# Moving three small buffers behind the output projection's weights, and one early sum matmul two chunks later, in a Mamba-2 layer

## The chip, the cores and the metric

The kernel runs on one core of a Trainium2 chip. The metric is the device time of one execution in microseconds (us), start of the program to its end. A profiled execution also has a span, from its first to its last recorded instruction, and all clock readings in the rows count from the start of that span.

## The reference

The layer takes x of shape (2, 512, 512), 1024 tokens in all, and returns x plus a Mamba-2 block plus a small feed-forward block, both applied to the layer-normed x. Cut to what matters here:

```python
y = (Y_diag + Y_off).reshape(b, L, H, P) + D_res       # the scan, 8192 channels per token
xg = scan_out * silu(gate)
xr = xg.reshape(b, L, G, INTER // G)                   # G = 8 groups of 1024 channels
xr = xr * rsqrt(mean(xr * xr, axis=-1, keepdims=True) + EPS)
normed = xr.reshape(b, L, INTER) * norm_weight
return normed @ out_proj_w.T                           # 8192 -> 512
```

The change lies in the last four lines: a norm over each of 8 groups of channels, then the output projection.

## The kernel before

The program has four stages. The last one, the output projection, follows the scan, whose results it reads back from DRAM (`gated_dram`). It runs over 8 groups of 1024 channels (j = 0 to 7) and, in each, over 8 chunks of 128 tokens, so 64 chunks n = 0 to 63. One chunk is 8 products of 128 channels by 128 tokens with 128 channels by 512 outputs (i = 0 to 7), and each product is three matmuls (`mm3`, L60 to L62), because both sides are split into a high and a low part: 24 matmuls a chunk, 192 a group. The stationary side is a token chunk, `g_hi` or `g_lo`. The moving side, 512 columns long, is the weight: groups with even j use `o_hi0` and `o_lo0`, which lie in the memory of `x_hi` and `x_lo` and carry these names in the rows; groups with odd j use buffers of their own, `o_hi1` and `o_lo1`, shown as `o_hi` and `o_lo`.

The group norm needs one factor per token, which is applied when a chunk's sum leaves PSUM. For each four chunks (h = n // 4) the following happens:

- ScalarE copies the chunk to `g_hi` (L1185) and squares it into `g_sq` (L1187). Its copy for chunk n waits until TensorE has finished chunk n - 4.
- VectorE subtracts to get `g_lo` (L1278), adds the squares up (L1209 to L1212), and after the fourth chunk turns and reduces them into `g_fold` (`fold`, L1218 and L1221).
- TensorE multiplies `g_fold` by the constant `same` into `sum_bank` (L1314). It does so in the middle of chunk 1, 5, 9 and so on, between i = 3 and i = 4.
- VectorE takes the mean (`mean`, L1230 to L1233) in its round of the chunk after next, ScalarE the root (L1173), VectorE the inverse (`inverse`, L1240 to L1243).
- `finish` (L1252) scales the chunk's sum in PSUM and adds it to `acc`; it follows five chunks behind, and signals `added`. There are four banks of PSUM for chunks, so TensorE starts chunk n only when chunk n - 4 is `added`.

Beside that, ScalarE and VectorE prepare one eighth of the next group's weights in each round (`weights_hi` L1168, `weights_lo` L1258). All waits are semaphores written by hand, and each engine works through its own list in the order of the code.

Buffers are laid out in SBUF in the order in which the code asks for them, each start being rounded up to 32 bytes. In the program before, `o_hi1` starts at byte 165984 of each partition and `o_lo1` at 182368, both 32 bytes past a multiple of 64. `x_hi` (1472), `x_lo` (17856), `g_hi` and `g_lo` start at multiples of 64. In stage one the moving weights `fw_hi` (129504) and `fw_lo` (137696) start 32 bytes past a multiple of 64, too.

Of the kernel before, what the change touches and what calls it, by code (L numbers as in the profile page):

```python
# [26 lines left out]
P = 128  # L27
# [11 lines left out]
CH = 128  # L39
NC = SEQ // CH  # L40
# [3 lines left out]
KG = TILES // RG  # L44
# [10 lines left out]
SQ = 32  # L55


def mm3(pe, out, a_hi, a_lo, b_hi, b_lo, first, last):

    pe.matmul(out, a_hi, b_hi, start=first, stop=False)  # L60
    pe.matmul(out, a_hi, b_lo, start=False, stop=False)  # L61
    return pe.matmul(out, a_lo, b_hi, start=False, stop=last)  # L62


def layer_kernel(nc, x, w_pairs, w_dt, params, dt_bias, a_log, norm_w, w_out,
# [6 lines left out]
    with ExitStack() as top:  # L72
# [3 lines left out]
        def sem(name):  # L76
            return sems.enter_context(nc.semaphore(name))

        def alloc(stack):
            def sb(name, shape, dt=F32):  # L80
                return stack.enter_context(nc.sbuf_tensor(name, shape, dt))

            def pb(name, shape, dt=F32):
                return stack.enter_context(nc.psum_tensor(name, shape, dt))

            return sb, pb
# [3 lines left out]
        sb, _ = alloc(top)  # L90
# [16 lines left out]
        s4 = {n: sem("b4_" + n) for n in ("hi", "sq", "lo", "red", "turned", "fold", "sum_full", "ms", "root", "rs", "out_full", "added",  # L107
                                          "o_hi", "o_lo", "nw")}
# [4 lines left out]
        def at4(n):  # L113

            return n + (1 + LEND)

        def lend4(eng, *owned):
            for n in owned:
                eng.sem_inc(s4[n], LEND)  # L119

        with ExitStack() as front:
            sb, _ = alloc(front)
# [11 lines left out]
            dtr = sb("dtr", [P, TC, HEADS])  # L134
            cs_tok = sb("cs_tok", [P, TC, HEADS])
            _, pb = alloc(front)
            bank = pb("bank", [P, 8, SEQ])
            par_bc = lambda z, g: par[:, (PAR_B if z else PAR_C) + g]
# [31 lines left out]
            sb, _ = alloc(one)  # L170
# [23 lines left out]
            sb, _ = alloc(front)  # L194
# [5 lines left out]
            sb, _ = alloc(two)  # L200
# [533 lines left out]
            with ExitStack() as three:  # L734
                sb, _ = alloc(three)
# [326 lines left out]
        with ExitStack() as four:  # L1062
            sb, pb = alloc(four)
# [5 lines left out]
            g_sq = sb("g_sq", [P, 2, KG, CH])  # L1069
            g_red = sb("g_red", [P, NC, CH])  # L1070
            g_turn = sb("g_turn", [P, NC, CH // SQ, SQ])
            g_fold = sb("g_fold", [P, NC * (CH // SQ)])
            same = sb("same", [P, P])
            own = sb("own", [P, CH // SQ])
            picked = sb("picked", [P, NC, CH // SQ])
            o_hi = [o_hi0, sb("o_hi1", [P, KG, HID], F32R)]
            o_lo = [o_lo0, sb("o_lo1", [P, KG, HID], F32R)]
            rms = sb("rms", [P, 2, 4, NC])
            out_bank = pb("out_bank", [P, OB, HID])
            sum_bank = pb("sum_bank", [P, 2, HID])  # L1080

            g_loaded = [sem(f"g_loaded{b}") for b in range(BATCH)]
            acc_loaded, ready4, out_stored, chain4 = sem("acc_loaded"), sem("ready4"), sem("out_stored"), sem("chain4")
# [72 lines left out]
            MASKS = 2 * (CH // SQ) + 3  # L1156
# [140 lines left out]
            @block.tensor  # L1297
            def _(pe):
                lend4(pe, "sum_full", "out_full")

                for n in range(RG * TC):
                    j, c, k = n // TC, n % TC, (n // TC) % 2
                    if c == 0:
                        pe.wait_ge(s4["o_lo"], at4(LATE - 1 if j == 0 else j * KG + (KG - 1)))
                    pe.wait_ge(s4["lo"], at4(n))
                    pe.wait_ge(s4["added"], at4(n - OB))
                    for i in range(KG):
                        if i == KG // 2 and n % NC == 1:
                            h = n // NC
                            if h == 0:  # L1310
                                pe.wait_ge(ready4, MASKS)
                            pe.wait_ge(s4["fold"], at4(h))
                            pe.wait_ge(s4["ms"], at4(h - 2))
                            pe.matmul(sum_bank[:, h % 2, 0:NC * (CH // SQ)], same[:], g_fold[:], start=True, stop=True).then_inc(s4["sum_full"], 1)  # L1314
                        if n == 0 and i >= LATE:
                            pe.wait_ge(s4["o_lo"], at4(i))
                        last = mm3(pe, out_bank[:, n % OB], g_hi[:, c % GB, i], g_lo[:, c % GB, i],
                                   o_hi[k][:, i], o_lo[k][:, i], i == 0, i == KG - 1)
                    last.then_inc(s4["out_full"], 1)
# [58 lines left out]
```

## Time and profile before

| | us |
|---|---|
| median of three runs | 1614.15 |
| lowest and highest | 1610.81, 1614.93 |
| the profiled execution, its own time | 1615.27 |
| its span | 1613.6 |
| TensorE busy in it | 1589.5 |
| the output projection's matmuls, first to last start | 1243.41 to 1609.88 |

The span and what lies around it (1.7 us) make the execution's own time. Sums over rows are made against 1615.27; the runs' median is 1.12 lower.

### The profile page before, as it was taken

What the parts mean: (1) busy time and instruction counts of PE and PEld (TensorE: products, weight loads), DVE (VectorE), ACT (ScalarE), POOL (GpSimd) and SP (SyncE); (2) the same over time, 40 slices, a digit from 0 to 9 for tenths busy, and PEclk for the clock granted to TensorE, in tenths of its full rate; (3) what the DMA queues carried; (4) which work ended last, traced back from release to release, by engine and by line L of the source; (5) the groups of instructions that cost most, each with busy time, mean ns of one, the idle gap of its engine ahead of it and who ended that gap; (6) DMA issues with size and microseconds to landing.
All of it is one profiled execution on the core that took longest, in us unless ns stands there. A gap on an engine that the chain in (4) does not pass through costs nothing. (4 is left out here: it accounts for less than half of the span.)

```text
span 1613.6 us, 28358 instructions
## 1 busy us (share of the span) xinstructions
PE 1589.5 (99%) x10364; PEld 1341.6 (83%) x10364; DVE 1167.3 (72%) x1991; ACT 1196.2 (74%) x2300; POOL 824.3 (51%) x506
## 2 busy tenths in 40 slices
PE   8999999999999999999999999999998899999999
PEld 7788788888888888888888888888886788888887
DVE  6877667676776777676766767676767878787784
ACT  4675688888888888888888888888888445444441
POOL 2253377676767677776767677776767000000000
PEclk9999999999999999999999999999999999999999
DMA  3022345555454645455464645455566644334411
GB/s 127 27 91 66 118 158 193 167 174 187 157 203 149 204 151 191 169 171 189 158 202 149 206 149 193 167 174 186 158 218 226 235 157 139 122 131 157 157 53 53
DMA packets 125897, 253.40 MB, mean 157 GB/s; under 512 B 8768, under 2 KB 44736, under 8 KB 123584
## 3 DMA queue, kind: packets, MB, share of 16 engines
q1 hardware_dynamic: 125760, 251.59, 46.2%
q8 instruction: 84, 1.38, 0.3%
q14 instruction: 53, 0.43, 0.1%
HBM read 212.76 MB, written 38.80 MB: 156 GB/s over the span
## 5 line engine op out<-in xcount | busy, mean ns | idle before, releaser
L60 PE MATMUL bank<-x_hi,w_hi 128*128 128x512 f32 x1152 | 461.8, 401 | 0.0
L62 PE MATMUL bank<-x_hi,w_lo 128*128 128x512 f32 x1152 | 449.4, 390 | 0.0
L61 PE MATMUL bank<-x_lo,w_hi 128*128 128x512 f32 x1152 | 448.3, 389 | 0.0
L261 DVE SCALAR_TENSOR_TENSOR hs<-bank,par,hs 128x511 f32<-128x511 f32 (+2 forms) x384 | 287.0, 747 | 175.4 <-ACT hs L253 166.3
L886 ACT ACTIVATE em<-rows,cs_tok 128x128 f32<-128x128 f32 x1024 | 311.9, 389 | 3.3 <-DMA rows<-cs_rows 3.3
L1036 POOL TENSOR_TENSOR cg<-grow,c_ch 128x768 f32<-128x768 f32 x128 | 295.8, 2335 | 3.6 <-DMA grow<-cs_grow 3.6
L158 POOL TENSOR_TENSOR w_lo<-w_raw,w_hi 128x1024 fp32r<-128x1024 f32 x73 | 224.5, 3075 | 104.5 <-ACT w_hi L154 104.5
L62 PEld LDWEIGHTS bank<-x_hi,w_lo 128*128 128x128 f32 x1152 | 216.2, 188 | 46.3
L61 PEld LDWEIGHTS bank<-x_lo,w_hi 128*128 128x128 f32 x1152 | 216.9, 188 | 40.7 <-issue 0.5
L60 PEld LDWEIGHTS bank<-x_hi,w_hi 128*128 128x128 f32 x1152 | 216.7, 188 | 40.3 <-issue 0.5
L1027 POOL TENSOR_TENSOR xw<-xd,to_end 128x384 f32<-128x384 f32 x128 | 104.1, 835 | 258.6 <-DVE xd L954 258.6
L963 DVE TENSOR_TENSOR em<-em,cb 128x1024 f32<-128x1024 f32 x128 | 188.5, 1472 | 1.1 <-ACT em L892 1.1
L1185 ACT ACTIVATE g_hi<-g_raw 128x1024 fp32r<-128x1024 f32 x62 | 65.8, 1061 | 165.7 <-PE out_bank L62 159.6
L852 PE MATMUL bank<-em,xd 128*64 128x128 f32 x2048 | 180.6, 276 | 2.0 <-POOL cg L1036 1.8
L253 ACT ACTIVATE hs<-bank,par 128x512 f32<-128x512 f32 x128 | 99.0, 773 | 112.6 <-PE bank L62 112.6
L986 DVE SCALAR_TENSOR_TENSOR yg<-hs,par,bank 128x512 f32<-128x512 f32 x128 | 95.3, 747 | 117.8 <-PE bank L856 64.8
L1044 POOL TENSOR_TENSOR yg<-yg,gate 128x512 f32<-128x512 f32 x128 | 164.9, 1310 | 1.6 <-DVE yg L986 1.6
L856 PE MATMUL bank<-cg,prev 128*64 128x128 f32 x1536 | 149.4, 273 | 0.0
L852 PEld LDWEIGHTS bank<-em,xd 128*64 128x64 f32 x2048 | 121.7, 137 | 25.1 <-issue 24.6
L892 ACT ACTIVATE em<-em 128x1024 f32<-128x1024 f32 x128 | 135.0, 1054 | 0.0
L977 DVE SCALAR_TENSOR_TENSOR prev<-prev,whole,bank 128x64 f32<-128x64 f32 x512 | 115.2, 277 | 17.2 <-ACT prev L898 12.2
L1278 DVE TENSOR_TENSOR g_lo<-g_raw,g_hi 128x1024 fp32r<-128x1024 f32 x62 | 76.0, 1225 | 61.4 <-ACT g_hi L1185 60.7
(177 smaller groups left out, 2653.2 us busy)
## 6 DMA issues: line engine op xcount, KB each, us to landing
rows<-cs_rows SPq DMA_DIRECT2D x128, 512.0 KB, 5.5
grow<-cs_grow SPq DMA_DIRECT2D x128, 384.0 KB, 7.1
w_raw<-w_pairs SPq DMA_DIRECT2D x73, 512.0 KB, 5.2
gated<-yg SPq DMA_DIRECT2D x128, 256.0 KB, 6.2
g_raw<-gated SPq DMA_DIRECT2D x15, 2048.0 KB, 8.2
cb<-w_out SPq DMA_DIRECT2D x16, 1024.0 KB, 5.1
cb<-x SPq DMA_DIRECT2D x4, 512.0 KB, 5.2
x_plus_ffn<-m_sb SPq DMA_DIRECT2D x8, 256.0 KB, 2.0
```

The costliest lines, as they stand in the source:

```text
L60: pe.matmul(out, a_hi, b_hi, start=first, stop=False)
L61: pe.matmul(out, a_hi, b_lo, start=False, stop=False)
L62: return pe.matmul(out, a_lo, b_hi, start=False, stop=last)
L158: pool.tensor_tensor(w_lo[:, slot], w_raw[:], w_hi[:, slot].bitcast(F32), ALU.subtract).then_inc(ring["lo"], 1)
L261: dve.scalar_tensor_tensor(dst[:, back:], bank[:, 0:SEQ - back], now[:, TAPS - 1 - back:TAPS - back], dst[:, back:], ALU.mult, ALU.add).th ...
L852: last = pe.matmul(y_bank[b][bass.ts(h, HD), c], xd[:, b, c, bass.ts(h, HD)], em[:, b, h, c], start=True, stop=c == 0)
L856: last = pe.matmul(y_bank[b][bass.ts(h, HD), c], prev[:, b, c - 1, bass.ts(h, HD)], cg[:, b, h, c - 1], start=False, stop=True)
L886: act.activation(em[:, b, h, c], rows[:, b, h, bass.ts(c, CH)], ACT.Relu, scale=-1.0, bias=cs_at(t, b, c, h)).then_inc(s[DROPS[b]], 1)
L892: act.activation(em[:, b], em[:, b], ACT.Exp, scale=-1.0).then_inc(s["exp_done"], 1)
L963: dve.tensor_tensor(em[:, b].rearrange("p h c l -> p h (c l)"), em[:, b].rearrange("p h c l -> p h (c l)"), cb[:, b, q:q + 1].rearrange("p ...
L1036: pool.tensor_tensor(cg[:, b].rearrange("p h c l -> p h (c l)"), grow[:, b], c_ch[:, t % G, b:b + 1].rearrange("p b c l -> p b (c l)").to_ ...
L1044: pool.tensor_tensor(yg[:, b], yg[:, b], gate[:, t % 2, b], ALU.mult).then_inc(s["gated"], 1)
```

## The change

Three small buffers, `g_fold` (64 bytes a partition), `own` (16) and `picked` (64), are asked for after `rms` instead of ahead of `same`, `o_hi1` and `o_lo1`. With the rounding, 160 bytes go from in front of `o_hi1`: it now starts at byte 165824 and `o_lo1` at 182208, both multiples of 64. The other buffers that matmuls of this stage read keep a multiple of 64. And the sum matmul for h = 0 stands in front of chunk 3 instead of in the middle of chunk 1; those for h = 1 to 15 stay in the middle of chunk 4h + 1.

```diff
             g_turn = sb("g_turn", [P, NC, CH // SQ, SQ])
-            g_fold = sb("g_fold", [P, NC * (CH // SQ)])
             same = sb("same", [P, P])
-            own = sb("own", [P, CH // SQ])
-            picked = sb("picked", [P, NC, CH // SQ])
             o_hi = [o_hi0, sb("o_hi1", [P, KG, HID], F32R)]
             o_lo = [o_lo0, sb("o_lo1", [P, KG, HID], F32R)]
             rms = sb("rms", [P, 2, 4, NC])
+            g_fold = sb("g_fold", [P, NC * (CH // SQ)])
+            own = sb("own", [P, CH // SQ])
+            picked = sb("picked", [P, NC, CH // SQ])
...
+                def total(h):
+
+                    if h == 0:
+                        pe.wait_ge(ready4, MASKS)
+                    pe.wait_ge(s4["fold"], at4(h))
+                    pe.wait_ge(s4["ms"], at4(h - 2))
+                    pe.matmul(sum_bank[:, h % 2, 0:NC * (CH // SQ)], same[:], g_fold[:], start=True, stop=True).then_inc(s4["sum_full"], 1)
+
                 for n in range(RG * TC):
...
                     pe.wait_ge(s4["lo"], at4(n))
                     pe.wait_ge(s4["added"], at4(n - OB))
+                    if n == NC - 1:
+                        total(0)
                     for i in range(KG):
-                        if i == KG // 2 and n % NC == 1:
-                            h = n // NC
-                            if h == 0:
-                                pe.wait_ge(ready4, MASKS)
-                            pe.wait_ge(s4["fold"], at4(h))
-                            pe.wait_ge(s4["ms"], at4(h - 2))
-                            pe.matmul(sum_bank[:, h % 2, 0:NC * (CH // SQ)], same[:], g_fold[:], start=True, stop=True).then_inc(s4["sum_full"], 1)
+                        if i == KG // 2 and n > NC and n % NC == 1:
+                            total(n // NC)
```

TensorE's list in the middle of chunk 1, before the change:

```order
5100 L60 MATMUL out_bank<-x_hi,g_hi 128x512
5101 L61 MATMUL out_bank<-x_lo,g_hi 128x512
5102 L62 MATMUL out_bank<-x_hi,g_lo 128x512
5103 L1314 MATMUL sum_bank<-g_fold,same 128x16 [waits b4_ms,b4_fold,ready4]
5104 L60 MATMUL out_bank<-x_hi,g_hi 128x512
5105 L61 MATMUL out_bank<-x_lo,g_hi 128x512
```

After the change the matmul is gone from there, and TensorE's list shows it at the front of chunk 3 (L1307 is its line in the new text):

```order
5137 L61 MATMUL out_bank<-x_lo,g_hi 128x512
5138 L62 MATMUL out_bank<-x_hi,g_lo 128x512
5139 L1307 MATMUL sum_bank<-g_fold,same 128x16 [waits b4_fold,ready4,b4_ms,b4_added,b4_lo]
5140 L60 MATMUL out_bank<-x_hi,g_hi 128x512
5141 L61 MATMUL out_bank<-x_lo,g_hi 128x512
```

The second half of chunk 1 and the whole of chunk 2, 36 matmuls, now stand ahead of it. The next wait in TensorE's list after that, in the changed program, is that of chunk 4 for a free bank and its own data:

```order
5162 L61 MATMUL out_bank<-x_lo,g_hi 128x512
5163 L62 MATMUL out_bank<-x_hi,g_lo 128x512
5164 L60 MATMUL out_bank<-x_hi,g_hi 128x512 [waits b4_added,b4_lo]
5165 L61 MATMUL out_bank<-x_lo,g_hi 128x512
5166 L62 MATMUL out_bank<-x_hi,g_lo 128x512
```

That wait stood there before as well. The lists of VectorE, ScalarE and SyncE in this stage have the same instructions in the same order.

## Rows read from the trace of the kernel before

**Rows 1.** The profile page: busy time, share of the span, instructions.

```profile
PE 1589.5 (99%) x10364; PEld 1341.6 (83%) x10364; DVE 1167.3 (72%) x1991; ACT 1196.2 (74%) x2300; POOL 824.3 (51%) x506
```

**Rows 2.** Busy time by stretch (PE, PEld, DVE, ACT, POOL), granted clock, DMA.

```profile
1300.00:1340.00 40.00, 40.00 (x174) 32.28 (x173) 32.22 (x62) 18.78 (x23) 0.00 (x0) 1.00 0.37 131
```

**Rows 3.** Timeline, TensorE: starts of four groups, last matmul; columns start us, length us.

```profile
1296.26 0.40 PE L60 MATMUL out_bank<-o_hi,g_hi 128*128 128x512 f32 x1
...
1341.68 0.40 PE L60 MATMUL out_bank<-x_hi,g_hi 128*128 128x512 f32 x1
...
1385.74 0.40 PE L60 MATMUL out_bank<-o_hi,g_hi 128*128 128x512 f32 x1
...
1564.70 0.40 PE L60 MATMUL out_bank<-o_hi,g_hi 128*128 128x512 f32 x1
...
1609.88 0.39 PE L62 MATMUL out_bank<-o_hi,g_lo 128*128 128x512 f32 x1
```

**Rows 4.** Timeline, TensorE in stage one: two rows, ten matmuls apart.

```profile
44.31 0.39 PE L61 MATMUL bank<-fw_lo,x_hi 128*128 128x512 f32 x1
...
46.65 0.40 PE L62 MATMUL bank<-fw_hi,x_lo 128*128 128x512 f32 x1
```

**Rows 5.** Timeline, TensorE, chunks 1 to 4: the wait, then starts of chunks.

```profile
1252.91 0.39 PE L62 MATMUL out_bank<-x_hi,g_lo 128*128 128x512 f32 x1
1257.35 0.58 PE L1314 MATMUL sum_bank<-g_fold,same 128*128 128x16 f32 x2 [4.04 <-issue]
1257.76 0.77 PE L60 MATMUL out_bank<-x_hi,g_hi 128*128 128x512 f32 x1
...
1274.23 0.39 PE L60 MATMUL out_bank<-x_hi,g_hi 128*128 128x512 f32 x1
```

**Rows 6.** Timeline, VectorE, its rounds for chunks 3 to 7.

```profile
1256.56 0.69 DVE L1221 TENSOR_REDUCE g_fold<-g_turn 128x16 f32<-128x512 f32 x1
...
1263.27 0.75 DVE L1258 SCALAR_TENSOR_TENSOR o_lo<-cb,nw_now,o_hi 128x512 fp32r<-128x512 f32 x1
1264.36 1.23 DVE L1278 TENSOR_TENSOR g_lo<-g_raw,g_hi 128x1024 fp32r<-128x1024 f32 x1 [0.34 <-ACT g_hi L1185]
...
1267.44 0.75 DVE L1258 SCALAR_TENSOR_TENSOR o_lo<-cb,nw_now,o_hi 128x512 fp32r<-128x512 f32 x1
1268.11 0.17 DVE L1240 RECIPROCAL rms<-rms 128x4 f32<-128x4 f32 x1
...
1268.91 0.75 DVE L1252 SCALAR_TENSOR_TENSOR acc<-out_bank,rms,acc 128x512 f32<-128x512 f32 x1
...
1275.53 1.23 DVE L1278 TENSOR_TENSOR g_lo<-g_raw,g_hi 128x1024 fp32r<-128x1024 f32 x1 [1.50 <-ACT g_hi L1185]
...
1278.92 0.69 DVE L1221 TENSOR_REDUCE g_fold<-g_turn 128x16 f32<-128x512 f32 x1
...
1280.18 0.74 DVE L1252 SCALAR_TENSOR_TENSOR acc<-out_bank,rms,acc 128x512 f32<-128x512 f32 x1
```

**Rows 7.** Timeline, ScalarE, its rounds for chunks 4 and 5.

```profile
1259.65 1.06 ACT L1185 ACTIVATE g_hi<-g_raw 128x1024 fp32r<-128x1024 f32 x1 [4.64 <-DMA g_raw<-gated]
...
1261.56 0.71 ACT L1168 ACTIVATE o_hi<-cb,nw_now 128x512 fp32r<-128x512 f32 x1
1263.27 1.06 ACT L1185 ACTIVATE g_hi<-g_raw 128x1024 fp32r<-128x1024 f32 x1 [0.99 <-PE out_bank L62]
```

**Rows 8.** Timeline, TensorE: two earlier waits of about 2 us.

```profile
13.53 2.91 PE L622 MATMUL bank<-ident,xn 128*128 128x128 f32 x16 [2.11 <-DVE xn L536]
...
183.19 1.07 PE L832 MATMUL bank<-ident,hs 128*128 128x128 f32 x8 [2.18 <-PEq L731]
```

**Rows 9.** Stretches behind waits, columns as in rows 2.

```profile
14.20:17.60 3.40, 3.40 (x16) 3.07 (x15) 3.30 (x7) 2.34 (x4) 0.00 (x0) 0.53 0.58 231
...
183.20:186.60 3.40, 3.40 (x19) 2.96 (x20) 1.36 (x3) 1.43 (x2) 1.01 (x2) 1.00 0.63 126
...
1260.00:1263.50 3.50, 3.50 (x10) 2.68 (x9) 2.69 (x5) 2.50 (x4) 0.00 (x0) 0.50 1.00 384
```

## The prediction, written before the changed kernel ran

> **What bounds the kernel now.** The busy times come first. TensorE is busy for 1589.5 of 1613.6 us [rows 1]. In the output projection a stretch of 40 us holds 40 us of matmuls at the full clock (1.00), and VectorE is busy for 32 of them [rows 2]. So once this stage runs, its end is set by how fast TensorE gets through its list. Two things can move the end: the pace of the matmuls, and stretches in which TensorE waits or runs slowly.
>
> The pace is read from starts in the timeline, not from the mean durations: these are modelled and read 0.39 to 0.40 us for every matmul at full clock. The group from 1296.26 to 1341.68, which reads `o_hi` and `o_lo`, takes 45.42 us. The next, which reads `x_hi` and `x_lo`, takes 44.06 us, to 1385.74 [rows 3]. Both have 192 matmuls and two sum matmuls. The last group, with `o_hi` again, starts at 1564.70; its last matmul starts at 1609.88, so with one more step of about 0.23 us it takes 45.41. The difference is 1.36 us a group, or 7.1 ns a matmul.
>
> The timeline of the stage's first 30 us shows one long wait. The last matmul ahead of it starts at 1252.91. The sum matmul starts only at 1257.35, since it needs `g_fold`, whose row begins at 1256.56 and ends at 1257.25 [rows 5, 6]. Behind the wait the granted clock is half: 0.50 from 1260.00 to 1263.50 [rows 9], the level of 1.2 GHz, and a matmul's row is 0.77 us long there against 0.39 [rows 5]. Chunk 4 starts at 1274.23 [rows 5].
>
> **First part: the buffers.** Why do the two kinds of group differ by 7.1 ns a matmul? Instructions, shapes and stationary operands are the same, and the other engines do the same for either kind. What differs is where the moving operand lies: `x_hi` and `x_lo` start at multiples of 64 bytes, `o_hi1` and `o_lo1` 32 bytes off. A second place speaks for it. In stage one the moving `fw_hi` and `fw_lo` start 32 bytes off as well, and ten matmuls take 46.65 - 44.31 = 2.34 us there, 0.234 each [rows 4]. An `o` group comes to 0.2337 (45.42 less about 0.55 for its two sum matmuls, over 192) and an `x` group, in the same way, to 0.2266 [rows 3]. The 0.55 is an estimate: from its start to the next one the sum matmul took 0.41 us at half clock (1257.35 to 1257.76) [rows 5], and I put two thirds of that, 0.27, at full clock. After the change `o_hi1` and `o_lo1` lie as `x_hi` and `x_lo` do, so I give the `o` groups the `x` pace. Four groups of 1.36 us make **5.44 us**. The bounds are 0, if position is not the cause, and 5.44: no row shows a faster pace than the `x` groups'. I take the upper end, since both pairs of rows agree with it. What could eat it up is another engine that can't follow, but the `x` groups already run at this pace, with the same work on VectorE and ScalarE. The three small buffers cost nothing at their new place: their operations are those of before, and behind the first four chunks TensorE never waits for them.
>
> A rule of the Trainium skill speaks against this part. The page "TensorE: Matmul & The Clock Gate", section "Back-to-back issue gap", gives the gap between matmuls at full clock as the columns over 2.4 GHz plus about 2.5 ns, so it depends on the columns alone: 216 ns for 512 in every group. By that rule this part is worth 0. The rows, at 0.227 and 0.234 us for equal shapes, don't agree with it, and the sum goes by the rows.
>
> **Second part: the sum matmul.** Where the wait was, TensorE now goes on. From 1253.14 (one step after 1252.91) it has 12 matmuls of chunk 1, 24 of chunk 2, the sum matmul and 24 of chunk 3 ahead of chunk 4: 60 times 0.2267 us and about 0.27 for the sum matmul. The data are there: `g_fold` ends at 1257.25, and the sum matmul's turn comes at 1253.14 + 36 x 0.2267 = 1261.30, so it waits for nothing, with 4 us to spare. Chunk 3 then ends at 1253.14 + 13.60 + 0.27 = 1267.01. Before, chunk 4 started at 1274.23. That is 7.22 us earlier: 4.2 of wait and 3.0 from the half clock behind it. VectorE reads the sum only behind the `g_lo` that starts at 1264.36 [rows 6], so putting it later costs nothing there: before, it was there by 1257.9 [rows 5], and now by 1261.9.
>
> **What is late next.** Chunk 4 needs the bank of chunk 0, and so `finish` of chunk 0. Its row starts at 1268.91 and lasts 0.75, to 1269.66 [rows 6]. Before, chunk 4 came 4.6 us later than that; now it would be ready 2.6 us earlier, so TensorE waits here. How far does VectorE's round for chunk 5 move forward with TensorE? Its `g_lo` at 1264.36 had waited 0.34 us for ScalarE's copy, which had waited 0.99 us for TensorE's chunk 1 [rows 6, 7]. Chunk 1 is now done by 1256, so that copy follows `o_hi` of 1261.56 directly, at about 1262.2, and ends by 1263.3. VectorE is then bound by itself: `o_lo` starts at 1263.27, and the next operation follows 0.67 later, as 1267.44 to 1268.11 shows. That makes 1263.94, or 0.42 earlier. What stands ahead of it can't move: ScalarE's copy of chunk 4 at 1259.65 had waited 4.64 us for its DMA [rows 7]. So chunk 0 is added at 1269.24, chunk 4 starts at about 1269.33, and a new wait of 2.3 us stands in front of it. The gain is 1274.23 - 1269.33 = **4.90 us**: of 7.22, 2.3 are given back.
>
> Does another wait follow? Chunk 5 starts at 1274.8, and its middle, where the second sum matmul stands, comes at 1277.6. VectorE, now without pauses, starts its round for chunk 6 at 1269.15 and that for chunk 7 near 1273.1. In the rows `g_fold` ends 4.08 us into that round (1275.53 to 1279.61) and chunk 2 is added 5.39 us into it (1280.92) [rows 6]. That gives 1277.2 and 1278.5, against 1277.6 and 1280.3, when TensorE wants them. So 0.4 us of margin is left at the tightest place, and more behind it, as VectorE needs 32 of 40 us [rows 2].
>
> **The sum.** 1615.27 - 5.44 - 4.90 = 1604.9 us against the execution's own time. The median of the runs is 1.12 lower than that time, but a part of this may be a shorter stretch at half clock behind the old wait, which now goes anyway; I carry over half of it, which gives 1604.4. Into that I put one unknown: whether the new wait lowers the clock. Two waits of that length stand in the trace, 2.11 us and 2.18 us [rows 8]. Behind the first the clock read 0.53 for 3.4 us, behind the second it stayed at 1.00 [rows 9]. A stretch of 3.4 us at half clock costs 1.7 us. With even odds that is 0.8 more: **1605.2 us**.
>
> **The rivals.**
> - *Both savings come, with the clock as the open point* (0.88): 1603.8 (own time and sum less the full 1.12) to 1606.6, if the clock falls once, and 1608.0 if it stays low for as long as behind the old wait (3.0 us).
> - *Position is not the cause* (0.08). The `o` groups stay at 45.4 us, for example because of something else in that part of memory. Only the second part is left: 1615.27 - 4.90 = 1610.4, or 1609.3 with the runs' offset. For it speaks that the two pairs of rows are all there is; against it, that they agree to 1 ns.
> - *The early wait was hidden anyway* (0.02). If chunk 0 is added 4.9 us later than worked out, say because the DMA for chunk 4 lands later with TensorE reading beside it, only 5.44 are left: 1609.8. Nothing in the rows points to it.
> - *Slower* (0.02). The place is the new wait ahead of chunk 4: the clock falls there and does not come back soon. Each us at half clock costs 0.5, so the kernel is slower by 0.3% if the low stretch lasts longer than 2 x (10.3 + 4.8) = 30 us. It would give 1620 or more. The longest such stretch in rows 5 and 9 is about 6 us, so I hold it for very unlikely.
>
> **How the numbers follow.** About 0.3% (4.8 us) is what a measurement of this kernel can tell from no change, so faster means below 1609.3. The first case lies below it (0.88), half of the second does (0.04), and a little of the third (0.01): 0.93 faster, 0.05 the same, 0.02 slower. The range takes in the first case, with both ends of the clock and of the offset, plus 2.3 us below for runs like the lowest of before: 1601.5 to 1608.5.
>
> **What the changed profile would show.** First part: each group 44.1 us from start to start, whichever names it reads; if the `o` groups stay at 45.4, the step is wrong. Second part: no wait between chunks 0 and 3; the sum matmul near 1261.3 without one; a wait of about 2.3 us ahead of chunk 4, released by `acc` of L1252, which ends near 1269.2; chunk 4 near 1269.3, last matmul near 1599.5. The granted clock of the 7 us behind that wait tells whether it fell. I am wrong if the new wait is 4 us or longer, if the second sum matmul waits, or if the `o` groups keep their pace.

## The result, and the profile after

| | before | changed |
|---|---|---|
| median of seven runs, us | 1613.62 | 1607.44 |
| lowest to highest | 1610.81 to 1614.93 | 1606.28 to 1608.58 |
| the profiled execution, its own time | 1615.27 | 1606.28 |
| last matmul starts | 1609.88 | 1600.89 |

The ratio is 0.9962, with a 95% interval of 0.9952 to 0.9971: 6.1 us faster. The forecast was 1605.2 in a range of 1601.5 to 1608.5. The time lies 2.2 us above the forecast, inside the range. The gain is further off: the forecast was 9.0 us below the median that it knew (1614.15). The two profiled executions are 8.99 us apart, more than the medians, because the one of before lies above all seven of its runs and the one of after is the fastest of its own. Both numbers are needed below: the traces tell what happened, the medians what it is worth.

The timeline of TensorE in the changed kernel: first matmul of the stage, the moved sum matmul, chunk 4, three group starts and the last matmul.

```profile
1244.12 0.77 PE L60 MATMUL out_bank<-x_hi,g_hi 128*128 128x512 f32 x1 [6.19 <-DVE g_lo L1278]
...
1262.94 0.29 PE L1307 MATMUL sum_bank<-g_fold,same 128*128 128x16 f32 x2
...
1270.94 0.47 PE L60 MATMUL out_bank<-x_hi,g_hi 128*128 128x512 f32 x1 [2.15 <-DVE acc L1252]
...
1293.03 0.39 PE L60 MATMUL out_bank<-o_hi,g_hi 128*128 128x512 f32 x1
...
1337.04 0.39 PE L60 MATMUL out_bank<-x_hi,g_hi 128*128 128x512 f32 x1
...
1381.06 0.39 PE L60 MATMUL out_bank<-o_hi,g_hi 128*128 128x512 f32 x1
...
1600.89 0.39 PE L62 MATMUL out_bank<-o_hi,g_lo 128*128 128x512 f32 x1
```

Here and below, a group's time runs from its first matmul's start to that of the next group. Set against [rows 3], an `o` group takes 44.01 us (1293.03 to 1337.04) instead of 45.42, and an `x` group 44.02 (1337.04 to 1381.06) instead of 44.06. Set against [rows 5], the sum matmul shows no wait, and in its place a wait stands ahead of chunk 4, released by `acc` of L1252. All waits of TensorE between 1250 and 1400, as "who waited for whom" lists them (total, times, longest):

```profile
PE out_bank L60 <- DVE acc L1252: 2.1, 1, 2.1
```

The clock did not fall behind this wait in this execution. It did fall earlier, behind the wait at 183 us, where it had stayed up in the trace of before [rows 9]:

```profile
1271.00:1274.50 3.50, 3.50 (x16) 2.91 (x17) 3.43 (x6) 2.16 (x3) 0.00 (x0) 1.00 0.00 0
184.80:188.20 3.40, 3.40 (x11) 2.65 (x11) 1.36 (x3) 0.52 (x3) 1.62 (x2) 0.57 0.83 280
```

So the 8.99 us of the profiled pair split as follows. The stage's first matmul comes 0.71 later (1243.41 to 1244.12); nothing ahead of this stage was changed. From there to chunk 4 it takes 26.82 instead of 30.82: 4.00 won. From chunk 4 to the last matmul it takes 329.95 instead of 335.65: 5.70 won. The sum is -0.71 + 4.00 + 5.70 = 8.99.

In the timeline of ScalarE and VectorE, the copy of chunk 4 and the `finish` of chunk 0, the two ends of the chain that the new wait hangs on:

```profile
1261.29 1.06 ACT L1185 ACTIVATE g_hi<-g_raw 128x1024 fp32r<-128x1024 f32 x1 [5.84 <-DMA g_raw<-gated]
...
1270.04 0.75 DVE L1252 SCALAR_TENSOR_TENSOR acc<-out_bank,rms,acc 128x512 f32<-128x512 f32 x1
```

The DMA that brings chunk 4's data, from issue to landing (the last number, us), in the changed kernel:

```profile
g_raw<-gated SPq DMA_DIRECT2D x1, 2048.0 KB, 16.1
```

And in the kernel before:

```profile
g_raw<-gated SPq DMA_DIRECT2D x1, 2048.0 KB, 15.2
```

### The profile page after: what moved, and what is told of

It reads as the page before. It is cut to its first block and busy times, and to the rows that moved or that the text cites. A ratio compares the mean times of both kernels' runs of the same rounds, so it can differ in the third digit from the quotient of the medians.

```text
span 1604.6 us, 28358 instructions
## 1 busy us (share of the span) xinstructions
PE 1582.5 (99%) x10364; PEld 1340.7 (84%) x10364; DVE 1166.5 (73%) x1991; ACT 1195.6 (75%) x2300; POOL 823.5 (51%) x506
## 5 line engine op out<-in xcount | busy, mean ns | idle before, releaser
L60 PE MATMUL bank<-x_hi,w_hi 128*128 128x512 f32 x1152 | 462.5, 401 | 0.0
L62 PE MATMUL bank<-x_hi,w_lo 128*128 128x512 f32 x1152 | 449.8, 390 | 0.0
L61 PE MATMUL bank<-x_lo,w_hi 128*128 128x512 f32 x1152 | 448.8, 390 | 0.0
L62 PEld LDWEIGHTS bank<-x_hi,w_lo 128*128 128x128 f32 x1152 | 216.5, 188 | 46.3
L61 PEld LDWEIGHTS bank<-x_lo,w_hi 128*128 128x128 f32 x1152 | 217.3, 189 | 40.8 <-issue 0.5
L60 PEld LDWEIGHTS bank<-x_hi,w_hi 128*128 128x128 f32 x1152 | 217.2, 188 | 40.5 <-issue 0.5
```

## The experiments

Each median stands against that of the kernel before in the same set of runs: 1614.32 us for the buffers alone, the sum matmul alone, only `o_hi1` off and the late `acc`; 1613.81 for the late `acc` in the kernel before, the early stages' buffers, both of these and the stationary operands; 1613.50 for the sum matmul in front of chunk 2 and the three other distances.

### The buffers alone

```diff
 # the kernel before, with
-            g_fold = ...   (and own, picked, ahead of o_hi1)
+            g_fold = ...   (and own, picked, behind rms)
```

> The kernel before with only the three small buffers moved behind the weights, so that o_hi1 and o_lo1 start at multiples of 64 bytes; the sum matmul stays in chunk 1. Theory (position of the moving operand sets the pace): the o groups take 44.1 us from start to start instead of 45.4, the wait of 4 us in chunk 1 stays, and the time falls by 5.4 us, to about 1608.2 against a median of 1613.6 before, ratio 0.9966. Rival (something else in that memory): o groups at 45.4, ratio 1.000.

Measured: 1608.23, ratio 0.9966 (0.9954 to 0.9979), 5.5 us. The group starts:

```profile
1257.09 0.37 PE L1314 MATMUL sum_bank<-g_fold,same 128*128 128x16 f32 x2 [3.41 <-issue]
...
1294.67 0.39 PE L60 MATMUL out_bank<-o_hi,g_hi 128*128 128x512 f32 x1
...
1338.68 0.39 PE L60 MATMUL out_bank<-x_hi,g_hi 128*128 128x512 f32 x1
```

The wait is there, the `o` group takes 44.01. The layout alone gives what the first part forecast (5.44), and 0.6 us less than both parts together. So on top of the layout the move of the sum matmul is worth 0.6 us by the ratios, and the two intervals overlap.

### The sum matmul alone

```diff
 # the changed kernel, with
+            g_fold = ...   (and own, picked, back ahead of o_hi1)
```

> The changed kernel with the small buffers back ahead of the weights, so only the sum matmul is moved. Theory: a wait of 2.2 us ahead of chunk 4 takes the place of 4 us in chunk 1 and of 3 us lost at half clock; o groups at 45.4 us; the time falls by 1 to 4.9 us, ratio 0.997 to 0.9995, the rest of what the two changes gave together (6.2 us). Rival (the early wait was hidden anyway): ratio 1.000 and chunk 4 starting no earlier, counted from the first matmul of the stage.

Measured: 1612.29, ratio 0.9991 (0.9982 to 1.0), 1.5 us by the ratio and 2.0 by the medians. That is less than half of the 4.90 forecast, and the interval ends at no gain at all. Its trace shows where some of it stays. The start of chunk 4 in the timeline:

```profile
1269.52 0.47 PE L60 MATMUL out_bank<-x_hi,g_hi 128*128 128x512 f32 x1 [2.59 <-DVE acc L1252]
```

Stretches with the columns of [rows 2]: around the new wait, behind it, and further on.

```profile
1266.60:1269.50 2.90, 0.33 (x2) 0.01 (x1) 2.73 (x9) 2.90 (x5) 0.00 (x0) 1.00 0.01 5
1270.00:1273.60 3.60, 3.60 (x11) 2.81 (x11) 3.53 (x7) 1.73 (x3) 0.00 (x0) 0.59 0.04 9
1274.00:1277.00 3.00, 3.00 (x15) 2.47 (x14) 2.86 (x6) 0.06 (x1) 0.00 (x0) 0.99 0.86 324
```

Here the clock fell behind the new wait (0.59, and 11 matmuls in 3.6 us where 3.5 us of the changed kernel's trace had 16). From chunk 4 to the second sum matmul it took 9.88 us instead of the 8.24 of the changed kernel's trace: 1.6 us.

### Only o_hi1 moved off

```diff
+            pad0 = sb("pad0", [P, 8])          # 32 bytes
             o_hi = [o_hi0, sb("o_hi1", [P, KG, HID], F32R)]
+            pad1 = sb("pad1", [P, 8])
             o_lo = [o_lo0, sb("o_lo1", [P, KG, HID], F32R)]
```

> The changed kernel with 32 bytes put ahead of o_hi1 and 32 behind it, so that o_hi1 starts 32 bytes past a multiple of 64 and o_lo1 at a multiple of 64. Theory (each matmul pays for its own moving operand's start): in the o groups the matmuls of L60 and L62, which read o_hi1, are 7 ns apart from those of L61, which read o_lo1; an o group takes 2/3 of 1.36 us longer, 45.0 us, and the time is 3.6 us above the changed kernel's. Rival (a property of the region or of the pair): all three at one pace, 44.1 or 45.4 us a group.

Measured: 1609.83, ratio 0.9975 (0.9965 to 0.9984). The `o` group takes 44.90 us, against 45.0 expected:

```profile
1293.08 0.40 PE L60 MATMUL out_bank<-o_hi,g_hi 128*128 128x512 f32 x1
...
1337.98 0.39 PE L60 MATMUL out_bank<-x_hi,g_hi 128*128 128x512 f32 x1
```

The sum fits, the split does not. From start to start, the rows of L60, L61 and L62 take 0.230, 0.231 and 0.234 us on average in the `o` groups (steps next to a sum matmul left out), where L61, which reads `o_lo1`, should have been the fast one at 0.227. This was the first sign that "a multiple of 64 is fast" is not the rule: `o_lo1` is at one (182272).

### The load of acc behind chunk 4's data

```diff
                     sp.dma_start(g_raw[:, 0, :, 2 * CH:], ...)
-                    sp.dma_start(acc[:], ...).then_inc(acc_loaded, 16)
                     weights(1, 0)
                     sp.dma_start(g_raw[:, 1], ...).then_inc(g_loaded[1], 16)
+                    sp.dma_start(acc[:], ...).then_inc(acc_loaded, 16)
                     weights(1, 1)
```

> The changed kernel with the load of acc (2 MB) issued behind the second half of the first group's data instead of ahead of it. Theory (the new wait ahead of chunk 4 goes back to the DMA that brings chunk 4's data): that data lands about 5 us earlier, ScalarE copies chunk 4 before 1257, chunk 0 is added before TensorE wants its bank, and the wait of 2.2 us ahead of chunk 4 is gone; the time is 2 us below the changed kernel's, ratio to before about 0.995. Rival (VectorE's own work sets it): the wait stays above 1.5 us. Another rival: acc now lands too late for finish of chunk 0 and the wait moves there.

Measured: 1604.10, ratio 0.9940 (0.9928 to 0.9953). The DMA for chunk 4 lands in 10.1 us, ScalarE copies chunk 4 at 1255.28, and `finish` of chunk 0 starts at 1266.88. Issue to landing of that DMA:

```profile
g_raw<-gated SPq DMA_DIRECT2D x1, 2048.0 KB, 10.1
```

ScalarE's copy in the timeline:

```profile
1255.28 1.06 ACT L1185 ACTIVATE g_hi<-g_raw 128x1024 fp32r<-128x1024 f32 x1 [0.47 <-DMA g_raw<-gated]
```

From 1250 to 1400 TensorE waits for nobody. From the stage's first matmul to the second sum matmul it takes 32.81 us, against 35.06 in the changed kernel's trace. So the new wait hung on that DMA, as the prediction's chain said, and not on VectorE's own work. By the ratios the edit is worth about 3.5 us over the changed kernel. The pair of traces shows 2.25 of that. A clock that has no wait left to fall behind gives 0.8 more on average: four of the eight traces with the sum matmul in front of chunk 3 and `acc` in its old place lost 1.6 us there, which the changed kernel's own trace did not. About 0.5 is left, within what the intervals leave open.

### The same, in the kernel before

The same edit as above, made to the kernel before.

> The kernel before with only the load of acc issued behind the first group's second half; sum matmul in chunk 1 and buffers as before. Theory (in the kernel before, the wait of 4 us for g_fold is the only one, and the data of chunk 4 was no limit): ratio 1.000, within 0.001; the wait in chunk 1 stays at 4 us, since g_fold hangs on chunks 0 to 3. Rival: the early DMA moves g_fold forward as well, ratio 0.998 or less.

Measured: 1614.61, ratio 1.0003 (0.9994 to 1.0012). The wait for `g_fold` stays, and nothing is won. TensorE's only wait between 1250 and 1400:

```profile
PE sum_bank L1314 <- issue: 3.9, 1, 3.9
```

Chunk 4's DMA is a limit only once the sum matmul has been moved.

### The sum matmul in front of chunk 2

```diff
-                    if n == NC - 1:
+                    if n == NC - 2:
                         total(0)
```

> The changed kernel with the sum matmul in front of chunk 2 instead of chunk 3. TensorE then waits about 1.5 us for g_fold ahead of chunk 2, and the wait ahead of chunk 4 shrinks by as much; chunk 4 starts when it did. If the clock falls behind long waits only, it falls less often behind two waits of 1.5 and 1 us than behind one of 2.5: 0 to 1 us below the changed kernel's. Rival (the low clock follows the sum of the waits): no difference from the changed kernel.

Measured: 1605.16, ratio 0.9944 (0.9931 to 0.9958), against 0.9962 (0.9952 to 0.9971) for chunk 3; the intervals overlap a little. The two waits:

```profile
1257.36 0.25 PE L1307 MATMUL sum_bank<-g_fold,same 128*128 128x16 f32 x1 [0.36 <-DVE g_fold L1221]
...
1269.14 0.47 PE L60 MATMUL out_bank<-x_hi,g_hi 128*128 128x512 f32 x1 [0.41 <-DVE acc L1252]
```

From start to start these are gaps of 0.75 and 0.80 us, less than expected, and the clock does not fall. Chunk 4 starts 25.87 us after the stage's first matmul, not "when it did" (26.82): in this trace its DMA landed in 15.2 us, as in the kernel before. I had expected the same chunk 4 and at most 1 us; that part of the expectation was wrong.

### The early stages' buffers

```diff
-            warm = sb("warm", [P, 1])
+            warm = sb("warm", [P, 16])         # its two uses still take one element
```

> The changed kernel with the one-element buffer warm of the first stages made 64 bytes long instead of 32, which moves every buffer behind it (fw, wd, fa, xd, em, cg, hs and others) from 32 bytes past a multiple of 64 to a multiple of 64. Theory (a matmul pays 7 ns where its operand starts off a multiple of 64): the 96 matmuls over fw_hi and fw_lo and the 96 over wd and fa in stage one go from 0.234 to 0.227 us apart, worth up to 1.3 us; the 128-column matmuls of the scan may gain too, but stand beside waits. 0 to 2 us below the changed kernel's. Rival (stage one's pace has another reason): 0.234 stays.

Measured: 1606.86, ratio 0.9954 (0.9940 to 0.9968), inside the interval of the changed kernel. The timeline of stage one, two rows that are seventeen matmuls of `wd` and `fa` apart:

```profile
18.62 0.40 PE L60 MATMUL bank<-x_hi,wd_hi 128*128 128x512 f32 x1
...
22.59 0.39 PE L62 MATMUL bank<-x_hi,fa_lo 128*128 128x512 f32 x1
```

And two that are ten matmuls of `fw` apart:

```profile
44.39 0.39 PE L61 MATMUL bank<-fw_lo,x_hi 128*128 128x512 f32 x1
...
46.70 0.39 PE L62 MATMUL bank<-fw_hi,x_lo 128*128 128x512 f32 x1
```

That is 0.2335 us for `wd` and `fa`, and 0.231 for `fw` (0.234 before, [rows 4]), though all of them now start at multiples of 64. The theory asked for 0.227 in both. It is false as it stood: this was the second sign.

### Both of these

The late `acc` and the 64 bytes of `warm`, on the changed kernel.

> The changed kernel with acc loaded behind the first group's second half, and with warm at 64 bytes. If the two savings add: the 3.3 us that the late acc gave below the changed kernel, and what the 64 bytes of warm give (0 to 2 us); ratio to before 0.993. Rival: what is gained in front comes back as a wait, ratio 0.994 as with the late acc alone.

Measured: 1603.49, ratio 0.9933 (0.9920 to 0.9945), the lowest of all. It beats both kernels clearly; against the late `acc` alone (0.9940) the intervals overlap.

### The stationary operands moved off

```diff
+            pad0 = sb("pad0", [P, 8])
             g_hi = sb("g_hi", [P, 4, KG, CH], F32R)
             g_lo = sb("g_lo", [P, 4, KG, CH], F32R)
+            pad1 = sb("pad1", [P, 8])
             g_sq = sb("g_sq", [P, 2, KG, CH])
```

> The changed kernel with 32 bytes ahead of g_hi and 32 behind g_lo, so that the stationary operands of the output projection start 32 bytes past a multiple of 64 and the moving ones stay at multiples of 64. Theory A (either operand pays): all eight groups take 45.4 us from start to start and the time is 8 x 1.38 = 11 us above the changed kernel's, as the wd and fa matmuls of stage one, with a stationary operand off, read 0.234 too. Theory B (only the moving operand pays): groups stay at 44.0.

Measured: 1615.84, ratio 1.0011 (1.0002 to 1.0020), slower than the kernel before. An `o` group and the `x` group behind it:

```profile
1294.01 0.40 PE L60 MATMUL out_bank<-o_hi,g_hi 128*128 128x512 f32 x1
...
1339.24 0.40 PE L60 MATMUL out_bank<-x_hi,g_hi 128*128 128x512 f32 x1
...
1384.46 0.40 PE L60 MATMUL out_bank<-o_hi,g_hi 128*128 128x512 f32 x1
```

45.23 and 45.22 us: the `o` and the `x` groups are slow alike, by 1.2 each, 9.7 over eight (11 were expected). The position of the stationary operand counts as well. The two pads also moved `o_hi1` and `o_lo1` on by 64 bytes, so only the `x` groups show the stationary side alone.

### Three other distances

```diff
+            shift = 4                           # and 1, and 16: elements of 4 bytes
+            o_own = [sb(f"o_own{z}", [P, KG * HID + 16], F32R)[:, shift:shift + KG * HID]... for z in range(2)]
+            o_hi = [o_hi0, o_own[0]]
+            o_lo = [o_lo0, o_own[1]]
```

> The changed kernel with o_hi1 and o_lo1 starting 16 bytes past a multiple of 64. If any start off a multiple of 64 costs the same: o groups at 45.4 us. If only the distance of 32 bytes costs: o groups at 44.0.

> The changed kernel with o_hi1 and o_lo1 starting 4 bytes past a multiple of 64. As for 16 bytes: 45.4 us an o group if any start off a multiple of 64 costs the same, 44.0 if not.

> The changed kernel with o_hi1 moved on by 64 bytes, to a multiple of 128; all the fast operands so far start 64 bytes past a multiple of 128. If the grain is 64 bytes: o groups at 44.0 us. If it is 128 with an offset of 64: 45.0 or more.

Each of the two buffers is also 64 bytes longer here, so `o_lo1` moves on by 64 bytes more than `o_hi1`. One execution each, so only the group times are used. An `o` group's start and end in the timeline, at 4 bytes:

```profile
1294.29 0.40 PE L60 MATMUL out_bank<-o_own,g_hi 128*128 128x512 f32 x1
...
1340.31 0.40 PE L60 MATMUL out_bank<-x_hi,g_hi 128*128 128x512 f32 x1
```

And at 64 bytes:

```profile
1294.60 0.40 PE L60 MATMUL out_bank<-o_own,g_hi 128*128 128x512 f32 x1
...
1339.65 0.39 PE L60 MATMUL out_bank<-x_hi,g_hi 128*128 128x512 f32 x1
```

| `o_hi1`, `o_lo1` start at | past a multiple of 512 | `o` group, us |
|---|---|---|
| 165824, 182208 (changed kernel) | 448, 448 | 44.01 |
| 165984, 182368 (before) | 96, 96 | 45.42 |
| 165856, 182272 | 480, 0 | 44.90 |
| 165840, 182288 (16 bytes) | 464, 16 | 44.97 |
| 165828, 182276 (4 bytes) | 452, 4 | 46.02 |
| 165888, 182336 (64 bytes) | 0, 64 | 45.05 |

The row with 64 bytes decides: both buffers start at multiples of 64, and the group is slow. A multiple of 64 is not enough, and nor is it that both operands agree modulo 64, as they do in this run. What all fast matmuls of 512 columns have in common is that both operands start at the same place in a stretch of 512 bytes: `x_hi` (1472), `x_lo` (17856), `g_hi` (120256), `g_lo` (136640), the scan's `w_hi` (88000) and the changed kernel's `o_hi1` all lie 448 past a multiple of 512. The converse was not tried: whether it is this place itself or that the two operands agree, and whether 512 or a smaller power of two counts, is not shown.

## Why the prediction was right and where it was wrong

**The pace and its price held.** "Four groups of 1.36 us make 5.44": 5.70 in the traces from chunk 4 to the last matmul, 5.5 by the ratio of the layout alone. The rival that position is not the cause is out: moving buffers and nothing else changed the pace, in both directions and on either operand's side. 512 columns took 0.227 us a matmul in the fast groups and 0.237 in the slowest (46.02 us a group), by where the operands lay. That is also against the rule that the prediction took from the Trainium skill, page "TensorE: Matmul & The Clock Gate", section "Back-to-back issue gap", where the gap follows from the columns alone. The section gives the 216 ns for a single matmul on its own, which the prediction left out, and a second figure, about 131 ns at 512 columns, for a stream of weight loads and matmuls, as this stage is. The rows agree with neither.

**The reason given was too simple.** The prediction put the pace down to a start at a multiple of 64 bytes. That is false (0, 64 past a multiple of 512: 45.05 us). The forecast held by luck in this: the edit, in reaching a multiple of 64, reached the very offset of `x_hi`, and the prediction had set the price by `x_hi`. With 64 bytes more in front, at a multiple of 64 as well, 1.04 of the 1.41 us a group would have stayed away. The support from stage one failed, too: at multiples of 64 `wd` and `fa` stay at 0.2335, and `fw` comes down only to 0.231.

**The chain of the second part held, row by row.** The sum matmul went in without a wait. The new wait stands ahead of chunk 4, hangs on `finish` of chunk 0, and goes back to chunk 4's DMA. From the copy of chunk 4 to the next round's `g_lo` of VectorE it took 1265.58 - 1261.29 = 4.29 us, as worked out (1263.94 - 1259.65). No third wait followed: in the changed kernel `g_fold` ends at 1278.63, and the second sum matmul starts 0.55 us later, against a margin of 0.4 worked out. (By the prediction's own terms the middle of chunk 5 and the start of chunk 6 come at 1277.5 and 1280.5, not at 1277.6 and 1280.3; nothing hangs on that.)

```profile
1277.94 0.69 DVE L1221 TENSOR_REDUCE g_fold<-g_turn 128x16 f32<-128x512 f32 x1
...
1279.18 0.29 PE L1307 MATMUL sum_bank<-g_fold,same 128*128 128x16 f32 x2
```

That the early wait was hidden anyway is out as well: with only the sum matmul moved, chunk 4 starts 26.76 us after the first matmul, not 30.82.

**The size of the second part was wrong.** The step that failed is the term "1274.23 - 1269.33 = 4.90 us". In the profiled pair it was 4.00, and in the runs 1.5 to 2.0 for the move alone and 0.6 on top of the layout. Three things are known to be in this.
- Chunk 4's data landed 0.9 us later after its issue, 16.1 us instead of 15.2. I had written that what stands ahead of the copy can't move; I had looked only for a gain. This explains 4.90 to 4.00. It is systematic: where `acc` is loaded in its old place, it is 15.0 and 15.2 in the two traces with the old wait, 15.2 with the sum matmul in front of chunk 2, and 16.0 to 16.4 in all eight with it in front of chunk 3.
- The clock behind the old wait was not always low for as long. It was low for 6.8 us in two of the three traces that have this wait (before, and the late `acc` in the kernel before) and for 3.4 in the third (the buffers alone); from the first matmul to the second sum matmul that makes 38.98 and 39.07 us against 37.67. So the 4.90 is 1.3 too much in one of three, 0.4 on average. The prediction named this possibility and allowed 0.56 for it.
- The clock fell behind the new wait in four of these eight traces, and cost 1.6 us where it did: the prediction's even odds and 1.7. But the 0.8 us for it stood beside the 4.90, as an extra, and belongs to this part's price.

Together: 4.90 - 0.9 - 0.4 - 0.8 gives 2.8, an estimate from so few traces. The interval of the move alone, 0 to 2.9 us, just holds it; the 1 to 2 us between it and the medians are not explained.

What stays open: why the DMA lands 0.9 us later. The bytes that the DMA engines moved in those 16 us hardly differ between the traces (353 to 436 GB/s in slices of 2 us from its issue before, 360 to 443 in the changed kernel), and TensorE was at work in the trace with 15.2 us in front of chunk 2 too, but for 0.75 us, so its activity alone is no sufficient reason. Why stage one runs at 0.2335 us a matmul is open, too.

## What to carry to other kernels

Read the pace of matmuls from the distance of group starts, not from the mean duration. The mean for L60 over this stage of the kernel before is 399 ns for the `o` groups and 401 for the `x` groups, the wrong way round, since the `x` groups take in the rows at half clock. The medians by tile (the middle number) do show the 8 ns:

```profile
L60 PE MATMUL out_bank<-x_hi,g_hi x256: 389/389/774, 1243.4 to 1564.0; 128*128 128x512 f32 x128
L60 PE MATMUL out_bank<-o_hi,g_hi x256: 392/397/482, 1296.3 to 1609.4; 128*128 128x512 f32 x128
```

So the prediction's reading that every matmul at full clock shows 0.39 to 0.40 us passed over a sign of the same difference. 768 such matmuls are 5.4 us. Where two groups of equal shape differ, give the slow operands the offset of the fast ones, and not just a round address. And when a wait is moved, follow the next one down to its DMA before counting the gain; here issuing `acc`, which is needed last, later was worth about 3.5 us by the ratios, more than the move of the sum matmul itself; without that move it was worth nothing.

## What the runs showed of the hardware

- Matmuls of 512 columns with fp32r operands took 0.227 us from start to start with both operands 448 bytes past a multiple of 512, 0.234 with the moving one at 96, 0.233 with the stationary one at 480, and 0.237 (46.02 us a group, taken as the others) with the moving ones at 452 and 4.
- The granted clock fell to one half behind the new wait in four of the eight traces that have the sum matmul in front of chunk 3 and `acc` in its old place, for 3.4 us each time. They are the four with the longest gaps from start to start (2.97, 2.97, 3.35 and 3.39 us); behind gaps of 2.44, 2.54, 2.57 and 2.89 it stayed up. Length alone is not the cause: behind the wait at 183 us, which the change does not touch, it fell in the changed kernel's trace and not in that of before. Behind two gaps of 0.75 and 0.80 us it stayed up.
- The four traces whose clock fell behind the new wait are also exactly the four whose clock had stayed up behind the wait at 183 us; in the other four it fell there, though the wait is 2.18 to 2.19 us in all eight. And in the four the clock rose earlier after the stage's first matmul (3.5 to 4.2 us after it, against 4.6 to 5.2), so TensorE was through with chunk 3 sooner and its gap was longer. Length of the gap and state of the clock thus go together here, and no run separates them. With the sum matmul alone, columns as in [rows 2]:

```profile
184.80:188.20 3.40, 3.40 (x17) 2.80 (x16) 1.31 (x3) 0.62 (x3) 1.62 (x2) 1.00 0.97 313
```

- One execution of a kernel can thus lose 1.7 us where another does not. It fits the spread of the runs (2.3 to 4.1 us from lowest to highest) and the profiled pair's 9.0 us against 6.1, but the timed runs have no rows that would show it.
